# First mixture of experts of a two-layer kernel: four token blocks made by a TensorE product, overflow weights loaded by SyncE, expert registers read by group

**Trace summary.** One profiled execution on the slowest core, in us unless ns is written; L12 is line 12 of the kernel. 1 busy time (PEld: TensorE's weight loads), 2 busy tenths in 40 slices (PEclk: granted clock), 3 DMA queues, 4 the chain that ended last, 5 costly groups with the idle time before them and its releaser, 6 DMA issues.

```text
span 467.4 us, 8512 instructions
## 1 busy us (share of the span) xinstructions
PE 364.4 (78%) x2785; PEld 320.4 (69%) x2785; DVE 304.3 (65%) x994; ACT 213.4 (46%) x596; POOL 211.9 (45%) x224
## 2 busy tenths in 40 slices
PE   2850599749989758798988898896798899589970
PEld 2740498726988647798978898895798566456770
DVE  4552121467958689989978487899973756247743
ACT  2220165015444314658766568574574744244300
POOL 4025857560000436636454345534573367076372
PEclk9965599958989986889999799899889899899995
DMA  3981357195000022242535424221353223723221
GB/s 100 324 279 35 100 156 233 52 365 167 0 1 1 0 62 47 62 99 53 142 106 147 130 63 117 77 47 45 75 187 128 81 85 124 275 59 103 73 63 45
DMA packets 30339, 50.34 MB, mean 108 GB/s; under 512 B 6884, under 2 KB 19551, under 8 KB 30201
## 3 DMA queue, kind: packets, MB, share of 16 engines
q1 hardware_dynamic: 24004, 36.55, 26.2%
q0 software_dynamic: 3888, 9.63, 6.7%
q10 hardware_dynamic: 2405, 3.63, 2.2%
HBM read 34.27 MB, written 12.92 MB: 101 GB/s over the span
## 4 chain that ended last, share of the span: by engine, by line
PE 42%; DVE 22%; issue 12%; POOL 9%; DMA 8%; ACT 4%; SPq 1%; POOLq 0%; ACTq 0%; DVEq 0%
PE top L1194 6%; PE mid L1333 5%; PE bank L1077 3%; PE top L1353 3%; DMA W<-in_qkv_w_groups_dram 3%; DVE BIG L1898 2%; PE top L1242 2%; PE bank L1261 2%; PE mid L1167 2%; DVE BIG L1894 2%; PE mid L1001 2%; POOL W2L L883 2%; PE bank L1181 2%; PE mid L1168 1%; DVE YT L2054 1%
## 5 line engine op out<-in xcount | busy, mean ns | idle before, releaser
L824 POOL TENSOR_TENSOR BIG<-BIG 128x512 f32<-128x512 f32 x21 | 26.8, 1276 | 40.7 <-DVE BIG L1898 36.5
L1577 ACT ACTIVATE XNS<-XNS,nm 128x256 f32<-128x256 f32 x64 | 32.1, 506 | 11.0 <-DVE nm L2059 10.9
L1577 ACT ACTIVATE YT<-YT,nm 128x128 f32<-128x128 f32 (+1 forms) x64 | 28.6, 449 | 18.0 <-DVE nm L2059 18.0
L1333 PE MATMUL mid<-BIG,VBD 128*64 (+1 forms) x256 | 34.1, 411 | 3.4 <-ACT VBD L1550 2.9
L1168 PE MATMUL mid<-HL,HH 128*128 128x256 f32 (+1 forms) x128 | 36.7, 305 | 0.0
L715 POOL TENSOR_SCALAR ve<-mv 128x4 f32<-128x4 f32 x8 | 1.8, 231 | 74.6 <-DVE mv L1661 74.6
L1194 PE MATMUL top<-BIG,PTC 128*128 128x64 f32 x224 | 30.9, 281 | 4.8 <-ACT PTC L1561 4.8
L829 POOL TENSOR_TENSOR W2H<-BIG,HH 128x512 fp32r<-128x512 f32 x16 | 20.4, 1274 | 30.8 <-ACT HH L1513 30.8
L1194 PE MATMUL top<-VBD,PTC 128*128 128x64 f32 x224 | 30.7, 281 | 4.5 <-DVE OT L2084 3.4
L1194 PEld LDWEIGHTS top<-BIG,PTC 128*128 128x128 f32 x224 | 29.5, 203 | 6.3 <-ACT PTC L1561 6.2
L1194 PEld LDWEIGHTS top<-VBD,PTC 128*128 128x128 f32 x224 | 29.3, 202 | 5.7 <-issue 3.8
(11 more groups left out here) (400 smaller groups left out, 1123.3 us busy)
## 6 DMA issues: line engine op xcount, KB each, us to landing
ys_dram<-W ACTq DMA_DIRECT2D x13, 256.0 KB, 2.1
BIG<-in_L_ffn_packed_dram SPq DMA_DIRECT2D x5, 578.0 KB, 9.8
xs_dram<-_c_zero_rows_tailed_dram SPq DMA_DIRECT2D x1, 2112.0 KB, 14.4
VTH<-HH SPq DMA_DIRECT2D x16, 128.0 KB, 2.3
VTH<-W2H SPq DMA_DIRECT2D x16, 128.0 KB, 2.3
VTL<-HH SPq DMA_DIRECT2D x16, 128.0 KB, 2.3
VTL<-W2H SPq DMA_DIRECT2D x16, 128.0 KB, 2.4
BIG<-in_L_ffn_packed_dram SPq DMA_DIRECT2D x5, 384.0 KB, 4.1
```

The costliest lines, as they stand in the source:

```text
L824: pool.tensor_tensor(TS[:, r % 2], T1[:, r % 2], T2[:, r % 2], ALU.add).then_inc(d_ts, 1)
L1333: mm = pe.matmul(bank[2 + n % 3][h * HALF:(h + 1) * HALF, j * F1x2:(j + 1) * F1x2], XST[G % 3][:, x0:x0 + HALF], up_weights(p, h), start=T ...
L1577: ins = act.activation(pr, pr, ACT.Exp, bias=nm[:, n % 2, i, hd:hd + 1], scale=DH ** -0.5, accum_out=lD[:, n % 2, i, hd:hd + 1])
```

**Timings so far.**

| | before |
|---|---|
| median of 3 runs | 467.23 us (465.16 to 468.57) |
| the profiled execution | 469.24 us, span 467.4 us |
| PE busy | 364.4 us (78%) |
| DVE busy | 304.3 us (65%) |
| ACT busy | 213.4 us (46%) |
| POOL busy | 211.9 us (45%) |
| chain that ended last, by engine | PE 42%, DVE 22%, issue 12%, POOL 9%, DMA 8%, ACT 4% |

**Reference program.**

```python
gate_scores = softmax(x @ Wg + bg)                  # 8 experts
top1_idx = argmax(gate_scores)
h = silu(x @ W1[e] + b1[e])                         # 128 -> 512, e = top1_idx
y = (h @ W2[e] + b2[e]) * gate_scores[top1_idx]
...
topv, topi = top_k(h2 @ gate_w + gate_b, 4)         # 32 experts
y2 = sum_k softmax(topv)[k] * (silu(g) * u @ W_down[topi[k]])
```

**Patch.** The first four blocks no longer wait for the rows' way through memory. VectorE compares a row of the numbers 0 to 511 with each token's slot and so makes 8 matrices of 128 tokens by 512 slots; TensorE multiplies the normalised rows by them and sums in one bank, which is blocks 0 to 3 already transposed. The scatter and all four loads back stay as they were; block group 0 is loaded for its row numbers only. Blocks 4 to 7 are transposed two blocks later than the first up product instead of ahead of it. SyncE reads the 7 overflow experts into registers and loads their weights with plain DMAs in place of GpSimd's gathers. In the second mixture each group of four block pairs reads its own registers.

```diff
+        numbers = OT[:, 0, :]
+        OH0 = [v[:, i * 512:(i + 1) * 512] for v in (XT[:], YT[:], XR[:].rearrange("p u d -> p (u d)"),
+                                                     X1[:].rearrange("p u d -> p (u d)")) for i in range(2)]
...
+            sp.wait_ge(b_d, IDS0)
+            rows0 = nc.values_load_multi_w_load_instructions(ids[0:1, 0:NB0 - E0].bitcast(I32), engines=(mybir.EngineType.SP,),
...
+            rows_packed = t["L0_ffn_packed"].rearrange("e p k -> (e p) k")
+            for m in range(E0, NB0):
+                sp.wait_ge(b_yo, m - W_RING + 1)
+                sp.dma_start(pack[m % W_RING], rows_packed[bass.ds(rows0[m - E0], P), :]).then_inc(b_wo[m - E0][0], 16)
             sp.wait_ge(b_sb, 16 * NB0)
...
+            sp.dma_start(numbers, t["c_tokens"].partition_broadcast(P)).then_inc(b_fi, 16)
...
-                m = i + W_RING
-                if E0 <= m < NB0:
-                    pool.indirect_dma_start(pack[m % W_RING], None, rows_packed,
-                                            bass.IndirectOffsetOnAxis(ap=ids[:, m - E0:m - E0 + 1], axis=0),
-                                            bounds_check=E0 * P - 1, oob_is_err=False).then_inc(b_wo[m - E0], 16)
...
+            def first_blocks_by_product():
+                for u in range(NT):
+                    pe.wait_ge(b_oh, u + 2)
+                    mm = pe.matmul(bank[0][:, :], XNS[:, u, 0:P], OH0[u], start=(u == 0), stop=(u == NT - 1))
+                mm.then_inc(b_xp, 1)
...
-            blocks_transposed(0)
-            blocks_transposed(1)
+            first_blocks_by_product()
             up(0)
             up(1)
             for i in range(NB0):
-                if i in (4, 8):
+                if i in (2, 4, 8):
                     blocks_transposed(i // 4 + 1)
...
-            def where_loaded(b):
+            def where_loaded(G):
+                b, p0 = G // NG1, G % NG1 * GROUP1
                 pe.wait_ge(e_r, CONST1 + STEPS1 * b + IDS1)
-                return nc.values_load_multi_w_load_instructions(where1[b][:, 0:NOVER1], engines=(mybir.EngineType.PE,),
+                where[G % NG1] = nc.values_load_multi_w_load_instructions(where1[b][:, p0:min(p0 + GROUP1, NOVER1)], engines=(mybir.EngineType.PE,),
...
-                    where = where_loaded(b)
                     blocks_transposed1(G0)
+                    where_loaded(G0)
                     up1(G0)
...
                     if g + 1 < NG1:
+                        where_loaded(G0 + g + 1)
                         up1(G0 + g + 1)
...
             dve.tensor_tensor(slot[:], off0[:], rk[:], ALU.add).then_inc(b_d, 1)
+            slot_f = gm
+            dve.tensor_tensor(slot_f[:], off0[:], rk[:], ALU.add).then_inc(b_oh, 1)
+            dve.wait_ge(b_oh, 1)
+            dve.wait_ge(b_fi, 48)
+            for u in range(NT):
+                dve.tensor_scalar(OH0[u], numbers, slot_f[:, u:u + 1], None, ALU.is_equal).then_inc(b_oh, 1)
...
             blocks_out(0)
-            blocks_out(1)
             for i in range(NB0):
-                if i in (4, 8):
+                if i in (2, 4, 8):
                     blocks_out(i // 4 + 1)
```

More of the change, by code:

```diff
@@ L445, in flamingo_two_layers @@
         b_ex = sem("b_router_exp")
+        b_oh = sem("b_first_blocks_compared")
         b_fi = sem("b_rows_emptied_and_numbers_loaded")
@@ L452, in flamingo_two_layers @@
         b_w = [sem(f"b_experts_loaded{s}") for s in range(E0 // 2)]
-        b_wo = [sem(f"b_expert_gathered{s}") for s in range(NB0 - E0)]
+        b_wo = list(zip((sem("b_first_overflow"), sem("b_next_overflow"), s_id, s_w0, s_w1, s_b0, s_rl),
+                        (0, 0, 16, 96, 64, 96, 64)))
         b_up = sem("b_up_products")
@@ L541, in flamingo_two_layers @@
         e_yg = [sem(f"e_rows_gathered{i}") for i in range(TPB)]
-        e_w, e_xs, e_yg = b_w[0:4], (b_xs[0:4], b_yl + s_x), (e_yg, b_wo[0:TPB])
-        GATHERED0 = (0, 16)
+        e_w, e_xs, e_yg = b_w[0:4], (b_xs[0:4], b_yl + s_x), (e_yg, [sem(f"e_last_rows_gathered{i}") for i in range(TPB)])
         e_xk, e_tl, e_oh, e_oa = c_otp, d_kz, d_ns, s_mh
@@ L577, in rows_of @@
             return rows_in(t["x"][b])
+        IN_EXPERTS = "VectorE counts 0 or more experts and takes min(count, E0 - 1) * P"
         block = ctx.enter_context(nc.Block())
@@ L587, in expert_blocks @@
                   .then_inc(b_xs[g], 16)
+            sp.wait_ge(b_d, IDS0)
+            rows0 = nc.values_load_multi_w_load_instructions(ids[0:1, 0:NB0 - E0].bitcast(I32), engines=(mybir.EngineType.SP,),
+                                                             min_val=0, max_val=(E0 - 1) * P,
+                                                             skip_runtime_bounds_check_because=IN_EXPERTS)[1]
+            rows_packed = t["L0_ffn_packed"].rearrange("e p k -> (e p) k")
+            for m in range(E0, NB0):
+                sp.wait_ge(b_yo, m - W_RING + 1)
+                sp.dma_start(pack[m % W_RING], rows_packed[bass.ds(rows0[m - E0], P), :]).then_inc(b_wo[m - E0][0], 16)
             sp.wait_ge(b_sb, 16 * NB0)
@@ L732, in _ @@
                 inverse_roots(1, b, mv[:, b * TPB:(b + 1) * TPB, 1])
-            pool.wait_ge(b_fi, 32)
+            pool.wait_ge(b_fi, 48)
             pool.wait_ge(s_xn, 2 * NT)
@@ L742, in _ @@
             values_by_head(1)
-            rows_packed = t["L0_ffn_packed"].rearrange("e p k -> (e p) k")
-            pool.wait_ge(b_d, IDS0)
             for i in range(NB0):
@@ L993, in up @@
                 else:
-                    pe.wait_ge(b_wo[i - E0], 16)
+                    pe.wait_ge(b_wo[i - E0][0], b_wo[i - E0][1] + 16)
                 if i % 4 == 0:
@@ L1313, in up_weights @@
                 if h == 0 and p < NOVER1:
-                    return WALL[:, bass.ds(where[p], F1x2)]
+                    return WALL[:, bass.ds(where[p // GROUP1][p % GROUP1], F1x2)]
                 return WALL[:, p * PACK1:p * PACK1 + F1x2]
@@ L1318, in down_weights @@
                 if h == 0 and p < NOVER1:
-                    return WALL[:, bass.ds(where[p] + F1x2, D)]
+                    return WALL[:, bass.ds(where[p // GROUP1][p % GROUP1] + F1x2, D)]
                 return WALL[:, p * PACK1 + F1x2:(p + 1) * PACK1]
@@ L1365, in summed_by_token @@
                 mm.then_inc(e_oa, 1)
-            where = where_loaded(0)
+            where = {}
+            where_loaded(0)
             pe.wait_ge(d_t, 2 * (3 * NG - 1) + 1)
@@ L1376, in _ @@
             ranks(1)
+            where_loaded(1)
             up1(1)
@@ L1379, in _ @@
             hidden_transposed(0)
+            where_loaded(2)
             up1(2)
@@ L1779, in _ @@
             dve.wait_ge(b_d, SLOT0 + 5)
-            dve.wait_ge(b_fi, 32)
             dve.tensor_scalar(ids[:], ends[:], XNS[:, 0, P + 1:P + 2], None, ALU.add).then_inc(b_d, 1)
@@ L2137, in gathered_rows @@
                 u = b * TPB + i
-                dve.wait_ge(e_yg[b][i], GATHERED0[b] + 16 * TOPK)
+                dve.wait_ge(e_yg[b][i], 16 * TOPK)
                 for k in range(TOPK):
```

**Forecast.** The prediction took TensorE to set the first mixture's pace from the first up product to the last bias addition, and the second mixture's chain to be TensorE-bound. Sum: 467.2 - 9.5 + 1 = 458.7 us, range 454 to 464.

**After the run.** Faster: a run takes 2.6% less time than it did.

The changed kernel took 454.98 us (median of 4 runs, 452.79 to 456.57), the kernel before 466.68 us (4 runs, 465.16 to 468.57): ratio 0.974, 95% interval 0.969 to 0.980, or 11.7 us less. The profiled execution has a span of 454.7 us against 467.4 us.

What follows compares the result with a forecast made beforehand.

Steps and rivals of the forecast that it cites:

- first part: First mixture: returned rows in use at about 84 us instead of 93.6, a gain of 9.5 us.
- second: Second mixture: sixteen small register loads replace two large ones that each stopped TensorE for 2.8 us; 1 us lost in all.
- The product in the hole: First mixture, TensorE's wait for rows: 8 products take about 10.5 us; first up product near 48.5 us, six earlier.
- The price of a product: First mixture: 1.06 us near full clock; at half clock there, three products at about 1.8 us and five at 1.0.
- The later blocks and the gathers: First mixture: blocks 4 to 7 back at 53.6 us, 1.5 us to transpose and copy; 1.4 us of gathered-weight waits go.
- GpSimd keeps up: First mixture loop: GpSimd has 1.3 us of work for each 1.8 us block; rows in use at about 84 us.
- The registers of the second mixture: Second mixture: some small-load time hides behind queued matmuls, but fourteen new loads stand in a TensorE-bound chain; 1 us lost.
- the gain of the first mixture: From TensorE's earlier start to the use of the returned rows: 9.5 us gained.
- the term of the registers: Second mixture, small register loads: 1 us lost in all, estimated without a row for a small load.

**Why the prediction was right in its first part and wrong in its second.**

Forecast were 458.7 us, in a range of 454 to 464; measured were 454.98 us. The direction and the range held, and one of the two terms was wrong in sign.

**Main cause.** Of the 12.7 us between the two profiled executions (11.7 between the medians) 8.5 stand at the first use of the returned rows, and 3.2 more at the second register load of the second mixture. TensorE used to wait for the token rows' way through memory before it could start the first mixture. Now it makes the first four blocks meanwhile, and GpSimd has no gathers that would hold the later blocks up. From the tokens' slots to the first use of the returned rows the kernel took 56.7 us before and 47.3 us after. It took 54.2 us with the product alone taken out of the changed kernel (460.45 us in all), and 53.0 us with the gathers alone put back on GpSimd (462.96 us in all). So in this stretch SyncE's loads alone bring 2.5 us, the product alone 3.8, and together they bring 9.4: 3.1 us come only when both are there. The reason is on GpSimd: it has other work until 58.3 us in either case, and 22 DMAs at 1.3 us each from there end at 86.8, whereas 15 scatters end at 81.1.

**The product in the hole.** The mechanism held: the products filled the wait for the rows. Forecast was that 8 products take 10.5 us and the first up product starts near 48.5 us; it started at 48.57. That the two agree so closely is luck, since the products took only 9.1 us and the slots came 0.9 us later than in the trace of before. The price of a product was luck too. It was read from a 128x512 matmul of 1.06 us, said to have run near full clock; the granted clock was 0.50 there, and such a matmul is half a product. Two errors of a factor of two cancelled: in the changed kernel half a product takes 1.06 us at 0.50 and 0.59 at 1.00, starts 0.85 or 0.43 us apart, so a product takes about 1.8 us and 0.86 us, where 1.8 and 1.0 were forecast. The clock was at its low level (0.50) from 36 to 42.5 us and at 0.99 after that, with TensorE busy since 38.57. The Trainium skill, "TensorE: Matmul & The Clock Gate", Part 1, says that the array runs at 1.2 GHz when cold and at 2.4 GHz once kept busy; the two levels in this trace agree. The up matmuls behind took 2.92 us instead of 4.60. With blocks 0 to 3 taken from memory again and 14 products whose output nobody reads in the hole, the stretch from the slots to the rows' use was 52.1 us, against 54.2 without those products: 2.1 us of the product's 6.9 are clock and 4.8 are the earlier start.

**The later blocks and the gathers.** Forecast was that blocks 4 to 7 come back just when they are wanted, at 1.5 us for transposition and copy, and that GpSimd keeps up. TensorE waited 0.27 us for their load, transposed them in 0.66 us and waited 0.83 us for their copy, the last bias addition came at 78.20 us (forecast 77.7) and the rows were used at 85.09 (forecast about 84); of this, too, 0.9 us are the later slots. The gain at this point, forecast at 9.5 us, is 8.5 us as the traces stand and 9.4 us counted from the slots, which came 0.9 us later in the profiled execution after. That GpSimd keeps up came true, though only from about 66 us on: its first scatter stood at 58.29, 5.6 us after the first block's rows were ready, and from 66 us on it waits for the blocks. With the gathers put back on it, TensorE waited up to 1.18 us at a time for weights.

**The registers of the second mixture: the step that failed.** The prediction counted 1 us lost in all, for fourteen new small loads in a chain bound by TensorE. Measured is a gain: behind the rows' use the traces differ by 4.2 us, and with the one large load for each sequence put back alone the kernel took 459.37 us, 4.4 us above the changed kernel. In the traces 3.4 us (3.2 against the kernel before) arise at the second sequence, and none at the first. Two things were off. A small load of four registers takes 0.33 us, and it does not lengthen the chain: from one group's up products to the next it is 4.07 us with a small load between them and 4.07 without, so the load lies beside matmuls that are still running. The Trainium skill, "TensorE: Matmul & The Clock Gate", Part 2, "Step-by-step: what each phase is for", says that the sequencer goes on to the next instruction as soon as it has handed a matmul to the array; the unchanged 4.07 us agree. And the large load at the second sequence cost more than the 2.19 us that TensorE stood idle: TensorE had run for 0.63 us in the 3.7 us ahead of the up products, their clock was at 0.54, and the first 16 up products took 3.56 us, where they take 1.95 us without the idle time at 1.00. That is 2.19 + 1.61 = 3.8 us, less about half a microsecond of a longer wait for the block's copy with small loads (1.32 us instead of 0.86). The small load also stands behind the transposes where the large one stood ahead of them; whether size or place brings the gain was not parted.

**The sum.** The profiled spans differ by 8.5 + 4.2 = 12.7 us, the medians by 11.7; forecast were 9.5 - 1 = 8.5 us. So the gain of the first mixture was forecast to within 1 us, and nearly all that was missing is the term of the registers: a loss of 1 us forecast, a gain of about 3 measured.

**What to carry to other kernels.**

A hole on the critical engine, left by data that travel through memory, can be filled by making the first part of the data another way, if the rest arrives by the time that part is used up. Look then at what feeds the later part: the early start was worth 3.8 us with GpSimd's gathers still in the loop and 6.9 us without them. And when you price an idle stretch of TensorE, look at the clock behind it: here 2.2 us of idle cost about 3.8 at one place, in both traces that had it, and nothing at another place where TensorE waited for other engines soon after. Before taking a duration from a row, look at the granted clock of its own stretch, and count how many rows one product makes.

**What the runs showed of the hardware.**

- A register load on TensorE's queue took 2.79 us for 31 registers and 0.33 us for 4 (median; the longest 0.89), which is 0.09 and 0.08 us for each register. Two of the 16 small loads hold only 3 registers, and none took less than 0.33 us. The Trainium skill, "DMA: Bandwidth & Descriptors", "Latency and other measured facts", gives a floor of about 600 ns for a `tensor_load`; these loads, from a tensor on the chip, are under it, and the measurement decides here. On SyncE one load of 7 registers took 1.15 us, 0.16 us for each.
- Half of a float32 product of 128x512 took 1.06 us at a granted clock of 0.50 and 0.59 us at 1.00; eight products with the rise of the clock among them took 9.1 us.
- In another part of the kernel one weight load that landed after 6.1 us was followed by 2.69 us of idle TensorE and a stretch of 4 us at a granted clock of 0.50; in the kernel with the gathers back the same load landed after 3.9 us, the idle time was 0.52 us and the clock behind it 1.00. The first lost 4.4 us there, for a load that landed 2.2 us later. So one late DMA can cost more than its delay.
